# One load of three tiles of x split into three loads of one tile, in a macaron transformer block

### What does this kernel compute?

```python
def fp4_quant_dequant(x):          # blocks of 16 along the last dim
    xb = x.reshape(shape[:-1] + (shape[-1] // BLOCK, BLOCK))
    scale = jnp.maximum(jnp.max(jnp.abs(xb), axis=-1, keepdims=True) / 6.0, 1e-12)
    idx = jnp.searchsorted(_MID, jnp.abs(xb / scale))
    q = _GRID[idx] * jnp.sign(xb / scale) * scale
...
def fp4_linear(x, w):
    return jnp.einsum('bsk,nk->bsn', fp4_quant_dequant(x), fp4_quant_dequant(w))
...
# ffn: fp4_linear(silu(fp4_linear(x, w_gate)) * fp4_linear(x, w_up), w_down)
# attention: 16 query heads of 8, 4 key and value heads, l2 norm of q and k, rope, causal softmax
x = L0_attn_x                      # (8, 512, 128) float32
x = x + 0.5 * _L0_ffn_ref(_layernorm(x, axis=-1), L0_ffn_w_gate, L0_ffn_w_up, L0_ffn_w_down)
x = x + _L0_attn_ref(_layernorm(x, axis=-1), L0_attn_w_qkv, L0_attn_w_o)
x = x + 0.5 * _L0_ffn_ref(_layernorm(x, axis=-1), L0_ffn_w_gate, L0_ffn_w_up, L0_ffn_w_down)
```

### What was edited?

Tiles 1 to 3 of x are loaded by three transfers of 64 KB in place of one of 192 KB, from the same queue at the same place in its order. Each has a semaphore of its own, and TensorE waits on the semaphore of a tile ahead of its transpose, four waits in place of two.

```diff
-        l_x0, l_xrest, l_rope, l_wqkv, l_wo, l_gate, l_up, l_down, stored = (sem(n) for n in (
-            "x0_loaded", "xrest_loaded", "rope_loaded", "wqkv_loaded", "wo_loaded", "wgate_loaded", "wup_loaded",
+        l_rope, l_wqkv, l_wo, l_gate, l_up, l_down, stored = (sem(n) for n in (
+            "rope_loaded", "wqkv_loaded", "wo_loaded", "wgate_loaded", "wup_loaded",
             "wdown_loaded", "stored"))
+        l_x = [sem(f"x{t}_loaded") for t in range(NT)]
...
             sp.dma_start(rows_of(wraw, 0), three_rows(w_gate)).then_inc(l_gate, 16)
             sp.dma_start(rows_of(wraw, 1), three_rows(w_up)).then_inc(l_up, 16)
-            sp.dma_start(xd[:, 1:NT, :], xv[:, 1:NT, :]).then_inc(l_xrest, 16)
+            for t in range(1, NT):
+                sp.dma_start(xd[:, t, :], xv[:, t, :]).then_inc(l_x[t], 16)
             sp.dma_start(wraw[:, 2 * FP:2 * FP + FF], w_down).then_inc(l_down, 16)
             sp.dma_start(wqkv_sb[:, :], w_qkv).then_inc(l_wqkv, 16)
             sp.dma_start(rope_sb[:, :], rope).then_inc(l_rope, 16)
...
-                act.dma_start(x[:, 0:D], x_in[0:P, :]).then_inc(l_x0, 16)
+                act.dma_start(x[:, 0:D], x_in[0:P, :]).then_inc(l_x[0], 16)
...
             def transpose_x0(t, *emptied):
-                if t < 2:
-                    pe.wait_ge((l_x0, l_xrest)[t], 16)
+                pe.wait_ge(l_x[t], 16)
                 free(emptied)
```

### What did one profiled run look like?

One profiled execution on the slowest core, in us unless ns is written; L12 is line 12 of the kernel. 1 busy time (PEld: TensorE's weight loads), 2 busy tenths in 40 slices (PEclk: granted clock), 3 DMA queues, 4 the chain that ended last, 5 costly groups with the idle time before them and its releaser, 6 DMA issues.

```text
span 73.7 us, 1424 instructions; the slowest of 8 cores (72.9 to 73.7 us)
## 1 busy us (share of the span) xinstructions
PE 64.5 (88%) x401; PEld 40.8 (55%) x401; DVE 55.8 (76%) x220; ACT 52.5 (71%) x131; POOL 43.1 (59%) x93
## 2 busy tenths in 40 slices
PE   0979957998999898798998999999999997799970
PEld 0959735545578484355442472275323765699860
DVE  0147999899999999999688458566537999999810
ACT  3414579637748999899999997999799257557330
POOL 5607698887578937556697821780344048765600
PEclk9999999999999999999999999999999999999999
DMA  0796000000000000000000000000000000000121
GB/s 0 207 175 176 2 0 0 0 0 4 4 0 9 0 0 4 0 0 0 0 0 0 0 9 0 4 0 0 0 0 0 0 9 0 0 0 0 34 73 36
DMA packets 2503, 1.38 MB, mean 19 GB/s; under 512 B 320, under 2 KB 2496, under 8 KB 2496
## 3 DMA queue, kind: packets, MB, share of 16 engines
q1 hardware_dynamic: 2352, 1.23, 6.6%
q10 hardware_dynamic: 144, 0.07, 0.3%
HBM read 1.03 MB, written 0.26 MB: 18 GB/s over the span
## 4 chain that ended last, share of the span: by engine, by line
PE 48%; DVE 18%; POOL 14%; issue 12%; ACT 4%; POOLq 0%; DVEq 0%
PE psum L932 13%; PE psum L920 6%; PE psum L874 5%; PE psum L837 4%; POOL wq L328 3%; PE psum L846 3%; PE psum L828 3%; POOL rstd L335 3%; POOL xq L328 2%; PE psum L940 2%; DVE psum L543 2%; DVE h L621 2%; POOL wa L322 2%; PE psum L814 2%; PE psum L820 1%
## 5 line engine op out<-in xcount | busy, mean ns | idle before, releaser
L502 ACT ACTIVATE probs<-psum 128x1024 f32<-128x1024 f32 x20 | 19.4, 1033 | 0.6 <-PE psum L920 0.4
L773 PE MATMUL psum<-ident 128*128 128x128 f32 x46 | 9.2, 339 | 1.9 <-POOL ident L308 1.9
L932 PE MATMUL psum<-probs,v_sb 128*32 128x512 f32 x80 | 10.2, 601 | 0.5 <-DVE o_tok L721 0.4
L773 PEld LDWEIGHTS psum<-ident 128*128 128x128 f32 x46 | 8.2, 251 | 2.4 <-POOL ident L308 1.9
L322 POOL TENSOR_TENSOR ha<-h,hinv 128x352 f32<-128x352 f32 (+2 forms) x10 | 6.6, 666 | 4.7 <-DVE hinv L553 4.5
L335 POOL TENSOR_TENSOR rstd<-vareps,half 128x1 f32<-128x1 f32 x8 | 4.4, 549 | 8.0 <-ACT square L459 8.0
L390 POOL TENSOR_SCALAR_AFFINE_SELECT probs<-probs 128x1024 f32<-128x1024 f32 x6 | 6.5, 1092 | 1.5 <-ACT probs L502 1.5
L828 PE MATMUL psum<-wT,xT 128*128 128x352 f32 (+2 forms) x20 | 6.8, 430 | 0.5 <-ACT xT L427 0.4
L920 PE MATMUL psum<-qT,kT 32*128 32x512 f32 x40 | 6.5, 493 | 0.7 <-DVE kT L580 0.7
L469 ACT ACTIVATE sg<-psum 128x352 f32<-128x352 f32 (+2 forms) x10 | 4.0, 403 | 3.9 <-PE psum L828 3.9
L328 POOL TENSOR_TENSOR hq<-ht,hscale 128x352 f32<-128x352 f32 (+2 forms) x8 | 5.0, 636 | 2.2 <-DVE ht L569 2.2
(11 more groups left out here) (130 smaller groups left out, 164.2 us busy)
## 6 DMA issues: line engine op xcount, KB each, us to landing
out<-x_out SPq DMA_DIRECT2D x4, 64.0 KB, 1.6
wraw<-in_L_ffn_w_gate SPq DMA_DIRECT2D x1, 192.0 KB, 3.7
wraw<-in_L_ffn_w_up SPq DMA_DIRECT2D x1, 192.0 KB, 3.9
x<-x_in SPq DMA_DIRECT2D x1, 192.0 KB, 5.1
wraw<-in_L_ffn_w_down SPq DMA_DIRECT2D x1, 176.0 KB, 5.0
wqkv_sb<-in_L_attn_w_qkv SPq DMA_DIRECT2D x1, 96.0 KB, 4.8
x<-x_in ACTq DMA_DIRECT2D x1, 64.0 KB, 3.5
wo_sb<-in_L_attn_w_o SPq DMA_DIRECT2D x1, 64.0 KB, 4.2
```

Of the source, the lines that this page charges most:

```text
L502: act.activation(probs[:, at:at + PAIR * J * P], psum[:, first:first + PAIR * 512], ACT.Exp, scale=ATT_SCALE).then_inc(s_exp.of(n), 1)
L773: pe.matmul(bank(place, P), ident[:, :], ident[:, :], start=True, stop=True)
L932: ins = pe.matmul(bank(PV_BANK[t])[g * ROWS:(g + 1) * ROWS, :], cols(v_sb, kt * G + g, ROWS), group_probs(m, g), start=m == FIRST_STEP[t], ...
```

### How fast was the old version?

| what | value |
|---|---|
| median of 3 runs | 75.57 us (75.26 to 75.59) |
| time of the profiled execution | 75.39 us |
| its span, slowest core (core 7) | 73.7 us |
| spans of the 8 cores | 72.9 to 73.7 us |
| mean granted TensorE clock | 0.998 on core 0, 1.000 on the others |
| busy: PE, DVE, ACT, POOL | 88%, 76%, 71%, 59% of the span |
| PE busy tenths, first 8 of 40 slices | 0 9 7 9 9 5 7 9 |
| DMA GB/s, first 5 of 40 slices | 0, 207, 175, 176, 2 |

### What was expected?

The prediction took TensorE's filler products, not the split load, to bound the start; 0 removed and 0 added, give or take 0.1 us, gave 75.6 us, no change, range 75.2 to 76.0.

### Did it help?

The edit saved 0.71% of the run time.

The changed kernel takes 75.00 us (median) beside 75.56 us for the kernel before in the same rounds: ratio 0.9929, 95% interval 0.9902 to 0.9957. It is faster by 0.7%; no change was forecast.

The account below looks back on a forecast made before the run.

Parts of the forecast that it names:

- the first half: Start, TensorE: transposes of tiles 1 to 3 stand behind five filler products until 7.88 us; their load lands about 6.9.
- The second half: Start, TensorE: even if tile 1 lands a microsecond earlier, its transpose starts where it did; gain 0.
- Two more issues move w_down 1.04 us back: SyncE's queue: two added issues, 0.52 us each, make w_down, w_qkv, rope and w_o start 1.04 us later.
- backlog and slack hide it: w_down: queue backlog hides part of the delay; landing at 8.37 at worst leaves VectorE 0.33 us of slack.
- Gain on the path: 0: First ten microseconds: no engine waits for the load that is split, so 0 is removed.
- The way to slower: w_down lands at 9.37, VectorE waits 0.67 us, 0.43 us reach the end: 76.0 us; slower by over 0.5%: chance 0.19.

### Why was the prediction wrong?

**The main cause.** The change acts on loads that were issued before the one it splits. Tile 0 of x (ScalarE's queue) and the weight w_gate (SyncE's) are both issued at 0.8 us, and the start of the kernel waits for them. Behind them the old kernel hands over 192 KB of x at 1.81 us and 176 KB of the weight w_down at 2.33. With three loads only 64 KB are handed over at 1.83, the rest of x by 2.82, and w_down not before 3.30. The two first loads then land sooner on the cores where they had been late. In the profiled executions w_gate landed 2.8 to 3.7 us after its issue on the eight cores before and 2.7 to 3.4 after, and tile 0 2.6 to 3.5 before and 2.0 to 2.6 after; part of tile 0's step comes from the new numbers of the semaphores, with which its packets leave first. With these numbers and one load, tile 0 landed after 2.3 to 3.0 us and w_gate after 3.1 to 3.8. On the slowest core before, tile 0's transpose began at 4.37 us after a wait of 0.43; on every core after, at 3.73 or 3.74. The slowest span went from 73.7 to 73.0 us, the fastest stayed at 72.9, and the time went from 75.56 to 75.00 us, ratio 0.9929 (0.9902 to 0.9957).

**That it is the split.** With the split alone, everything else of the old kernel kept, the ratio was 0.9961 (0.9930 to 0.9992). On another chip it was 0.9971 (0.9937 to 1.0006), an interval that just includes no change. The mean span of the cores, which scatters less, fell by 0.16 us on both chips (standard error 0.02 and 0.04). With the new numbering of the semaphores alone, one load, the ratio was 0.9998 (0.9953 to 1.0043).

**That the later issues do it, without a split.** With one load of 192 KB issued at about 2.35 us and w_down at about 3.06, by waits on SyncE, the ratio was 0.9958 (0.9918 to 0.9998). The mean span of the cores fell by 0.19 us, and by 0.16 us with the split on the same chip (standard error 0.04 each). On another chip it fell by 0.08 us with only w_down held back, by 0.09 with the load of x held back (which moves w_down to 2.75 us), and by 0.05 with tile 1 split off but w_down left at 2.33. The steps from these to 0.16 or 0.19 are 0.07 to 0.14 us with a standard error of about 0.06, so how the gain parts over the two holds is not resolved. It fits all these runs that the bytes queued behind the first loads while they land are what counts, but no run counts them.

**Step by step.**

- The transposes of tiles 1 to 3 stand behind five filler products and do not wait for their load, so its earlier landing is worth nothing: the first half holds on the slowest core, whose trace was read, but not on all. In the same execution TensorE waited 0.60 us for the load on core 1 and 0.21 us on core 6. The second half holds all the same: with one paced load a core waited 0.86 us there and still had a span of 73.0 us.
- Two more issues move w_down 1.04 us back, and backlog and slack hide it: right. It was issued 0.97 us later, landed at 7.3 us on the slowest core of both kernels, and VectorE started on it at 8.09 without a wait.
- "Gain on the path: 0", by which the sum was nothing removed and nothing added: this is the step that failed. It asked who waits for the load that is changed. It didn't ask who waits for the loads in flight beside it. The trace of the old kernel had the hint: on the slowest core TensorE sat 0.43 us and VectorE 2.42 us until tile 0 and w_gate landed, and the spans of the eight cores followed the landing of tile 0 (72.9 or 73.0 us where it took up to 2.8 us, 73.3 to 73.7 where it took 3.1 or more). In place of the 0, tile 0's transpose came 0.63 us sooner on the slowest core, and the time fell by 0.56 us. Loads queued behind others were counted only as what hides a later issue, not as what can make the first loads late.
- The way to slower (a load's own cost on the queue makes w_down land at 9.37 us) didn't occur: w_down landed where it had.

**How a load on one queue reaches a load on another.** With tile 0's packets first in both, tile 0 landed 2.3 to 3.0 us after its issue beside one load of tiles 1 to 3 and 2.0 to 2.6 beside three, though it has ScalarE's queue to itself and they are on SyncE's. The Trainium skill, "DMA: Bandwidth & Descriptors", section "Issuing engines are not separate DMA queues", says that loads issued by different engines run on the same 16 DMA engines and interleave. The traces agree, by these landings of one execution each.

Tile 0's packets are known, as nothing else is on its queue in the start. Its last packet leaves at 3.29 us before and 2.77 after (mean of eight cores), and it lands at 3.87 and 3.17. So about a quarter of these 0.70 us, the split and the order of the packets together, lies behind the last packet, where the time until landing was 0.34 to 0.97 us before and 0.35 to 0.44 after. The Trainium skill, "DMA: Bandwidth & Descriptors", section "Latency and other measured facts", puts most of a transfer's fixed cost down to the receipt from the target memory, and says that it is smaller when HBM is less loaded. The shorter time behind the last packet goes the same way, but these loads write to SBUF, and no run here separates the two memories.

**What stays open.** Whether the order of the two first loads adds to the split: the changed kernel has 0.9929 and the split at the old order 0.9961, with intervals that overlap, and the order alone gave 0.9998, with a mean span lower by 0.04 us (standard error 0.02). The paced single load also had tile 0's packets first, so its 0.9958 is pace and order together; by what the order gave alone, little of it is likely to be the order's. Whether its first loads landed sooner isn't shown, as there is no trace of the old kernel on its chip; in its one profiled execution tile 0 took 2.2 to 2.6 us and w_gate 2.9 to 3.7. How the bytes behind lengthen the landing, at the memory or in the DMA engines, no run parts.

### What carries over to other kernels?

When a start waits on its first loads, ask of every load issued while they are in flight what it does to them, even if it is on another queue and nobody waits for it. Here 368 KB were handed over within half a microsecond; handing them over within 1.5 us took 0.16 us off the mean span, and spacing the issues by waits did as well as splitting the load, within the scatter. Where the time is that of the slowest of several cores, read the spans and the first waits of all cores: the spread of 0.8 us among cores with equal work was the most that could be had. To test a cause of this size, compare the mean span over all cores and executions: from one execution to the next of the old kernel it scattered by 0.08 to 0.14 us (standard deviation), the time by 0.26 to 0.32.

### What did the hardware show that was not expected?

- Two loads issued on two queues within 0.01 us of each other (0.80 and 0.81 us) started their packets in an order that held on all 8 cores of each profiled program, and that turned with things unrelated to them: with the numbers of the semaphores alone (w_gate ahead by 0.24 to 0.73 us, then tile 0 ahead by 0.20 to 0.37), or with a wait put further down SyncE's stream. It turned neither by the split alone nor by a wait ahead of w_down alone. Where both were issued at 0.80 or 0.81 us, ScalarE's issue took 0.43 or 0.44 us when its load came second and 0.41 to 0.43 when it came first. With the numbers of the semaphores alone the time did not change (0.9998).
- The same kernel before had a median of 75.41, 75.88 and 75.75 us on three chips, with mean spans of 73.23, 73.41 and 73.42: the chips differ by as much as the change is worth, so a kernel is to be compared with the one before on its own chip. That the first loads are what differs was not traced.
